# Maxima of attention scores taken for two heads and then one, and the first row of maxima issued between stack images

**Profiler page.** How to read it: one execution, slowest core, us unless ns; L and a number is a source line. 1 busy time by engine, 2 the same in 40 slices (tenths; PEclk the granted TensorE clock), 3 DMA queues, 4 the chain that set the end, 5 groups by cost and what they waited for, 6 DMA issues and landing times.

```text
span 256.6 us, 5459 instructions
## 1 busy us (share of the span) xinstructions
PE 230.8 (90%) x1864; PEld 176.8 (69%) x1864; DVE 200.4 (78%) x530; ACT 139.4 (54%) x324; POOL 104.6 (41%) x125
## 2 busy tenths in 40 slices
PE   7779989999999768789999998898998899999981
PEld 7679879899899645567877776676765545545450
DVE  3888988899896985677867777777485978888965
ACT  0351466586565466546876667667747524516250
POOL 2201358557556546433542224467365404010101
PEclk9799999999999999979999999999999999999995
DMA  3990000000699990443443545410000000101103
GB/s 100 251 318 1 0 0 3 1 0 4 103 115 118 119 102 0 84 95 76 86 103 94 94 97 95 92 32 4 0 3 1 3 0 0 46 12 37 46 0 107
DMA packets 24188, 15.68 MB, mean 61 GB/s; under 512 B 3069, under 2 KB 23522, under 8 KB 24162
## 3 DMA queue, kind: packets, MB, share of 16 engines
q1 hardware_dynamic: 22560, 14.06, 30.8%
q10 hardware_dynamic: 1602, 1.29, 2.2%
HBM read 4.26 MB, written 1.57 MB: 23 GB/s over the span
## 4 chain that ended last, share of the span: by engine, by line
PE 65%; DVE 19%; DMA 5%; issue 4%; ACT 2%; SPq 2%; POOL 1%; DVEq 0%; ACTq 0%
PE bank L1351 11%; PE bank L1583 7%; PE bank L1710 7%; PE bank L1461 6%; PE bank L1526 5%; DVE nmax L1028 5%; PE bank L1373 4%; PE bank L1464 4%; DVE xs_ring L891 3%; PE bank L1494 3%; PE bank L1362 3%; DMA stack<-nmax_t 3%; PE bank L1529 2%; DMA cst<-in_const 2%; PE bank L1475 2%
## 5 line engine op out<-in xcount | busy, mean ns | idle before, releaser
L1028 DVE TENSOR_REDUCE nmax<-bank 128x3 f32<-128x384 f32 x64 | 45.5, 752 | 20.6 <-PE bank L1464 20.5
L671 ACT ACTIVATE pt_ring<-bank 128x384 f32<-128x384 f32 x96 | 42.0, 491 | 20.2 <-PE bank L1496 19.6
L483 POOL TENSOR_SCALAR_AFFINE_SELECT pt_ring<-pt_ring 128x512 f32<-128x512 f32 x48 | 31.6, 660 | 49.8 <-ACT pt_ring L671 49.5
L1351 PE MATMUL bank<-xs_ring,toep 128*128 128x192 f32 x256 | 46.6, 328 | 1.0 <-DVE xs_ring L891 1.0
L1351 PEld LDWEIGHTS bank<-xs_ring,toep 128*128 128x128 f32 x256 | 41.8, 190 | 2.5 <-issue 1.2
L1461 PE MATMUL bank<-stack 96*128 96x128 bf16 x192 | 31.7, 250 | 4.3 <-DVE nmax L1028 3.0
L1464 PE MATMUL bank<-mask,ident 128*128 128x128 bf16 x192 | 31.6, 223 | 0.0
L450 POOL TENSOR_TENSOR parts<-rest_ring,parts 96x512 bf16<-96x512 f32 x16 | 18.7, 1171 | 22.3 <-ACT parts L603 22.3
L1461 PEld LDWEIGHTS bank<-stack 96*128 96x128 bf16 x192 | 18.6, 99 | 10.4 <-issue 6.4
L1494 PE MATMUL bank<-stack 97*128 97x256 bf16 x96 | 23.2, 277 | 1.3 <-DMA stack<-nmax_t 1.1
L1710 PE MATMUL bank<-parts,w_b 128*96 128x512 f32 (+1 forms) x60 | 23.1, 492 | 0.2 <-ACT parts L737 0.2
(11 more groups left out here) (153 smaller groups left out, 470.7 us busy)
## 6 DMA issues: line engine op xcount, KB each, us to landing
stack<-parts SPq DMA_DIRECT2D x96, 96.0 KB, 3.6
tok<-in_x_tok SPq DMA_DIRECT2D x4, 384.0 KB, 12.0
out<-xs_ring SPq DMA_DIRECT2D x4, 288.0 KB, 2.6
stack<-in_x ACTq DMA_DIRECT2D x2, 384.0 KB, 8.7
stack<-nmax_t SPq DMA_DIRECT2D x32, 1.5 KB
stack<-in_x SPq DMA_DIRECT2D x2, 192.0 KB, 4.5
stack<-in_x SPq DMA_DIRECT2D x1, 384.0 KB, 11.0
cst<-in_const SPq DMA_DIRECT2D x1, 384.0 KB, 11.0
```

Source lines behind the costliest of these rows:

```text
L483: nc.gpsimd.affine_select(out=v, in_=v, compare_op=ALU.is_ge, fill=0.0, base=0, pattern=[[0, 2], [0, 2], [1, P]], channel_multiplier=-1).t ...
L671: nc.scalar.activation(pt_ring[:, b % 2, h, :], bank[:, 3 + h % 2, 0:T + P], ACT.Exp, scale=float(HD) ** -0.5).then_inc(s_exp, 1)
L1028: last = nc.vector.tensor_reduce(nmax[:, b % 2, k:k + 3], bank[:, 0:3, first:first + (t + 1) * P], op=ALU.max, axis=AX.X, negate=True)
L1351: last = nc.tensor.matmul(dst, w, xs_ring[:, s, p, k].rearrange("p b c -> p (b c)"), start=(k == 0 and p == 0), stop=(k == NT - 1 and p == ...
```

**Starting point.**

| | before |
|---|---|
| time, median of 3 runs (lowest to highest) | 260.1 us (256.66 to 261.04) |
| profiled execution: time, span | 258.36 us, 256.6 us |
| mean granted TensorE clock | 0.976 |
| PE / DVE / ACT / POOL busy | 90% / 78% / 54% / 41% |
| share of the chain that ended last: PE, DVE, DMA | 65%, 19%, 5% |
| reductions of line 1028: count, busy | 64, 45.5 us (5% of the chain) |
| stretch 85 to 98 us (first batches): PE, DVE busy | 8.95, 11.44 of 13.00 us |
| stretch 129 to 141 us (loop): PE, DVE busy | 11.73, 9.09 of 12.00 us |

**Computes.**

```python
wei = jnp.einsum('bhqd,bhkd->bhqk', q, k) * scale
wei = jnp.where(causal[None, None], wei, -jnp.inf)
wei = jax.nn.softmax(wei, axis=-1)
out = jnp.einsum('bhqk,bhkd->bhqd', wei, v)
out = out.transpose(0, 2, 1, 3).reshape(B, T, C)
out = out @ w_proj
```

**Patch.** Four edits. `maxima` reduces banks 0 and 1 first and bank 2 second, each part in two reductions with a wait and a signal of its own, so that a group has four reductions and counts two signals. `scores_q` waits for the first part before its first two heads and for the second part before its third. The waits in the other places count twice as many signals. On VectorE the second maxima of batch 1 are taken before the rotation `rotate(0, n - 1, 1)` and not behind it. On the SyncE queue row 0 is issued between images 3 and 4, and images 4 and 5 follow it.

```diff
--- before.py
+++ after.py
@@ -376,8 +376,9 @@
                                  nmax_t[t * HEADS:(t + 1) * HEADS, b % 2, :]).then_inc(s_mrow[slot], 16)
 
             for b in range(RING):
+                if b == 4:
+                    max_row(0)
                 stack_image(b)
-            max_row(0)
             max_row(1)
             for b in range(2, B):
                 max_row(b)
@@ -1020,14 +1021,16 @@
 
             def maxima(b, g):
 
-                dve.wait_ge(s_sq, HEADS * b + 3 * (g + 1))
                 if g == 0:
                     wait(dve, s_mt, b - 1)
-                for t in range(NT):
-                    first, k = t * P, HEADS * t + 3 * g
-                    last = nc.vector.tensor_reduce(nmax[:, b % 2, k:k + 3], bank[:, 0:3, first:first + (t + 1) * P],
-                                                   op=ALU.max, axis=AX.X, negate=True)
-                last.then_inc(s_max, 1)
+                for heads in (slice(0, 2), slice(2, 3)):
+                    dve.wait_ge(s_sq, HEADS * b + 3 * g + heads.stop)
+                    for t in range(NT):
+                        first, k = t * P, HEADS * t + 3 * g
+                        last = nc.vector.tensor_reduce(nmax[:, b % 2, k + heads.start:k + heads.stop],
+                                                       bank[:, heads, first:first + (t + 1) * P],
+                                                       op=ALU.max, axis=AX.X, negate=True)
+                    last.then_inc(s_max, 1)
 
             def second_stats(k):
 
@@ -1118,8 +1121,8 @@
             rotate(0, n - 1, 0)
             maxima(1, 0)
             cosines(0, n - 1, 1)
+            maxima(1, 1)
             rotate(0, n - 1, 1)
-            maxima(1, 1)
             second_parts(0, n - 1, 0)
             maxima(2, 0)
             second_parts(0, n - 1, 1)
@@ -1451,8 +1454,10 @@
                 if g == 0:
                     pe.wait_ge(s_stack[slot], 16 * len(SLOTS) * (b // RING + 1))
 
-                wait(pe, s_max, 2 * b + g)
+                wait(pe, s_max, 2 * (2 * b + g) - 1)
                 for h in range(3 * g, 3 * g + 3):
+                    if h % 3 == 2:
+                        wait(pe, s_max, 2 * (2 * b + g))
                     if h == 2 and b in (1, 2):
 
                         pe.wait_ge(s_mtc, b)
@@ -1498,7 +1503,7 @@
 
             def transpose_max(b):
 
-                pe.wait_ge(s_max, 2 * (b + 1))
+                pe.wait_ge(s_max, 4 * (b + 1))
                 wait(pe, s_mtc, b)
                 if b == 2:
                     pe.wait_ge(s_qk, B)
@@ -1601,7 +1606,7 @@
                 if n + 2 < B:
                     transpose_max(n + 2)
                 if n == 13:
-                    pe.wait_ge(s_max, 2 * B)
+                    pe.wait_ge(s_max, 4 * B)
                     transpose_x2(0, 0)
                     transpose_x2(0, 1)
                     transpose_x2(1, 0)
```

**Forecast.** TensorE, in fixed order, was taken to bound the attention from 85 to 200 us. Maxima waits 1.2, plus row 0 and rotation 1.5, less split cost 0.3, gave 2.4 us: 260.1 to 257.7 us, range 255.2 to 260.8.

**After the run.** Run time went down by 1.3%.

| | before | after |
|---|---|---|
| time, median (lowest to highest), 4 runs each | 260.42 us (256.66 to 261.04) | 253.75 us (253.12 to 256.04) |
| ratio to before | | 0.9865, 95% interval 0.9816 to 0.9914 |
| profiled execution: time, span | 258.36, 256.6 us | 253.31, 251.6 us |
| mean granted TensorE clock | 0.976 | 0.987 |
| reductions of the maxima: count, busy | 64, 45.5 us | 128, 49.4 us |

The kernel became faster by 1.35%, some 3.5 us of 260; the ratio compares fast executions only, those within 1.5% of the fastest of the same kernel, which is why it is nearer to 1 than the quotient of the two medians, 0.974.

A forecast was written before the change was run, and what follows sets the result against it.

The forecast's parts named there:

- The maxima before first scores: TensorE's 3.0 us of waits before first scores: first two banks come 0.6 us earlier, so 1.2 us come back.
- The cost of the added reductions: VectorE, maxima: two more reductions for each of 32 groups add some 0.2 us a group, 7 us in all, mostly hidden.
- The 0.3 us charged to the path: Split's cost on busy VectorE around 85 to 98 us and later batches with extra statistics: gives 0.3 us back.
- The rotation behind the maxima: Start, VectorE: batch 1's maxima no longer behind the 1.60 us rotation; about 1.0 of the transposition's 1.4 us wait goes.
- Row 0 early, row 1 "should just arrive": SyncE queue: row 0 some 2 us earlier, its 1.1 us wait goes; row 1 near 96.5 not 90.7, wanted near 101.
- The 1.5 us counted for row 0 and rotation together: Start of attention: gains of early row 0 and of maxima before the rotation overlap in part, 1.5 us for both.
- the strongest contrary case in the prediction: Row 1 lands several microseconds late, holding later second scores; 7 us of added VectorE time only half hidden: 264 us.
- The sum: Whole kernel: 1.2 + 1.5 - 0.3 = 2.4 us gained, from 260.1 to 257.7 us; chance 0.88 within 2%.

**Why the prediction was right in direction and too small in size.**

**Main cause.** The change takes idle time out of TensorE at the start of the attention and around its first scores, and in the profiled execution a stretch at half clock went with it. At full clock it saves about 3.6 us: 1.95 us from the last convolution block to the first weighted values (21.15 to 19.20 us), 0.6 us from there to the weighted values of batch 1 (8.45 us, against 9.01 us with row 0 issued early and nothing else changed, where no low clock disturbs this stretch), and 1.1 us over the next fourteen batches (85.2 to 84.1). The 1.95 us are in the main four waits of TensorE: 1.12 us less before the transposition of batch 1's maxima, 1.13 us less for row 0, 0.97 us less for maxima before first scores, 1.50 us more for row 1. With the reductions split and nothing else changed the later 0.6 and 1.1 us are there as well (8.43 and 84.14 us), so they are the split's. At one and the same mean clock of 0.987 four executions of the kernel before took 256.3 to 257.3 us and two of the changed kernel 253.1 and 253.3, which is the same 3.6 us.

On top comes the clock: in the profiled execution of before it stood at half from about 111.4 to 114.8 us, which cost 0.9 us of the 9.91 between batches 0 and 1, and in that of the changed kernel not in the attention at all. Timed 25 times beside the experiments, the kernel before fell in two groups, twelve executions of 256.3 to 258.1 us with a mean clock of 0.980 to 0.994, and thirteen of 260.3 to 263.2 us with 0.961 to 0.970. That is how 6.7 us can lie between the two medians, 260.42 and 253.75 us, where 3.6 lie between executions at the same mean clock.

**The maxima before first scores: 1.2 us of waits forecast, 2.1 measured.** The forecast was that the next first scores get their first two banks 0.6 us earlier, and that 1.2 of 3.0 us of waits come back. The mechanism was right: taking two heads first lets TensorE write the first two banks while the third is reduced, and these waits fell from 3.0 us in four to 0.9 us in two. With the split alone, the row and the VectorE order left as before, the kernel had a ratio of 0.9933 (0.9857 to 1.0008), an interval that still includes no change. What failed was the size of this term. Two of the four waits went altogether (0.25 and 0.72 us) and two were halved (1.08 and 0.94 to 0.46 and 0.45 us). And the term held listed waits only, all of them ahead of 112 us, while 1.1 us more were saved behind them: the idle time of the weight loads before first scores, put down there to no releaser, fell from 4.7 us in 18 gaps to 2.0 us in 10 between batches 1 and 15, against which the waits for the normalised output grew there from 2.3 to 3.4 us. That these short gaps are banks released earlier is likely, but was not tried.

**The cost of the added reductions: 7 us of VectorE forecast, 3.9 measured** in the reductions (45.5 to 49.4 us busy). A group of four takes 1.54 us where two took 1.42: of the fixed part of 122 ns, worked out from single reductions, about half is hidden when they follow each other. The 0.3 us charged to the path were not found either; from batch 1 to batch 15 the time fell by 1.1 us. One trace of the cost is there: the longest wait for the normalised output rose from 0.7 to 1.0 us.

**The rotation behind the maxima: 1.0 us forecast, 1.1 measured** at the transposition itself (1.43 to 0.31 us of wait). But alone this edit made the kernel slower if anything, 261.33 us and a ratio of 1.0122 (0.9995 to 1.0249): TensorE only arrived earlier at the missing row 0, waited 2.04 us and not 1.13, and then ran at half clock. Taken out of the changed kernel it left 254.73 us, against 253.75, with intervals that overlap.

**Row 0 early, row 1 "should just arrive": half right.** The 1.1 us wait for row 0 went. The forecast had row 1 go out at 96.5 us and not at 90.7, and wanted near 101. It did go out at 96.55 us and land at 101.0 us. But the 90.7 was a misreading: the maxima of batch 1 are copied out only at 95.2 us in the kernel before, and row 1 went out there at 95.26 us, so it lost 1.3 us and not 5.8. And the date on which it is wanted was wrong: TensorE asked for it at 102.29 us in the kernel before and at 99.53 us in the changed one, since more time was saved ahead of it than the forecast counted, and so waited 1.50 us. The 1.5 us counted for row 0 and rotation together measured about 0.75 (1.12 + 1.13 - 1.50) by the waits, and at most 1.0 by the time of the stretch. So the strongest contrary case in the prediction, a row 1 that comes late, was real in kind and too dear in size: 1.5 us once, not several microseconds, and nothing behind it waits for rows again.

**What the prediction had no term for: TensorE's clock.** The queue's edit looks small by its waits, 1.1 us gone against 1.5 us new. Without it, split reductions and new order kept, the kernel took 257.68 us against 253.75, and 22.57 us against 19.20 from the last convolution block to the first weighted values. TensorE then stood 1.96 us before row 0 and worked at a granted clock of 0.50, its level of 1.2 GHz, from 100 to almost 107 us. Sixteen useless products of 256 columns were put into that wait: in the profiled execution the clock stayed at 1.00 there and the stretch took 19.98 us. So 2.6 us of the 3.4 were the clock, and 0.8 us are what the queue's edit saves at full clock. That the idle time is what brought the clock down rests on this one pair of profiled executions; the medians, 257.68 and 255.37 us, do not confirm it, as the kernel before was 2.3 us lower in the second set of timings as well. The Trainium skill, page "TensorE: Matmul & The Clock Gate", section Terms, gives the penalty of such a stretch as its length times one minus the clock ratio, half its length here. The trace has somewhat less: 2.6 us for some 6.8 us at half clock. TensorE is busy 5.96 of 6.00 us there, and 5.44 of 6.00 us behind the wait at full clock, so part of the slower work probably fills gaps that it would have had anyway.

**The sum.** 2.4 us were forecast at 257.7 us; the ratio 0.9865 on the 260.1 us it started from is 256.6 us. The median itself, 253.75 us, lies below the range of 255.2 to 260.8 us, because all four executions of the changed kernel had a mean clock of 0.979 or more, while the 260.1 us lie next to the slower group of the kernel before; that part was not foreseen. The change is within 2% by the ratio, which sets like executions side by side, and 2.6% by the quotient of the medians. The 3.6 us at full clock are 1.2 us more than the sum. The split gave more than its term (about 2.6 us, 0.97 + 0.6 + 1.1, for 1.2 less 0.3) and the two edits of the start less than theirs (at most 1.0 for 1.5), so two errors partly cancel, which was luck.

**Left open.** The half clock did not follow every wait, nor a wait only. It came within 1 us behind waits of 1.65, 1.65, 1.96 and 2.04 us in four other profiled executions, but not behind the 1.50 us in the changed kernel; in the kernel before it came at 111.4 us behind two shorter waits, and in every profiled execution some lies between 8 and 22 us, ahead of the change. Why one such stretch brings it and another does not was not tried, nor was a kernel in which row 1 goes out before image 5.

**What to carry to other kernels.**

Price a wait of TensorE twice: by its length, and by what the granted clock does behind it; behind a wait of 2 us it cost 2.6 us more in one profiled execution here. Before two medians are compared, set the mean granted clock of every execution beside them: the kernel before gave two groups whose means, 257.1 and 261.3 us, lie 4 us apart. Where a reduction guards several PSUM banks that are rewritten one by one, release them in the order in which they are wanted; the added instructions cost VectorE 0.12 us a group and gave TensorE 1.7 us behind the first weighted values alone. A small transfer moved ahead of large ones must be weighed with the next small one, which now stands behind them. Edits that shorten one path should be tried together: the order of VectorE only moved 0.9 us of waiting from the transposition to the missing row 0 as long as that row came late.

**What the runs showed of the hardware that was not expected.**

The granted clock differs between executions of one and the same kernel, and the time follows it: 256.3 us at 0.987 and 263.2 us at 0.961 for the kernel before. Useless products on TensorE in an idle stretch made that stretch shorter, 19.98 us and not 22.57, as the clock stayed at 1.00 behind them. The two DMAs of row 1 in the changed kernel, 1.5 KB each, needed until about 101.0 us when issued from 96.55 us behind two images of 96 KB a DMA; the chain of waits puts 3.64 us of that on the transfer of the second:

```profile
96.55 0.75 SPq L375
97.30 0.04 issue
97.34 3.64 DMA stack<-nmax_t
```
